# A graph network on one core: the rows sorted by source are laid out by rank across all rooms, and eight tiles of each room are read back earlier

## The chip, the core and the metric

The kernel runs on one core of one Trainium2 chip. The metric is the device time of one execution in microseconds; less is better. TensorE is called PE here, VectorE DVE, ScalarE ACT, GpSimd POOL and SyncE SP, as in the profile.

## What is computed

A gated graph layer is followed by an edge-feature layer, over 6250 nodes and 106,250 directed edges (sorted by `dst`), all with 128 features:

```
att = sigmoid(x[src] @ W_att[:d] + x[dst] @ W_att[d:] + b_att)
aggregated = segment_sum((x[src] @ W_msg + b_msg) * att, dst)
h_new = GRU(aggregated, x); batch norm over the nodes
x = layernorm(x + that)
agg_in = segment_sum(edge_features, dst); agg_out = segment_sum(edge_features, src)
new = x @ W_node.T + agg_in @ W_in.T + agg_out @ W_out.T + glob @ W_glob.T + bias
x = layernorm(x + new)
```

The part that the change is about is `agg_out`: a sum of edge rows by *source*, while the edges arrive sorted by destination.

## The kernel before, in words

**Rooms, chunks, tiles.** The nodes are cut into 49 rooms (`NB`) of 128; the last room has 106. The edges come in 104 chunks (`NC`) of 1024, each 8 tiles of 128 rows. A row is 132 floats: 128 features, the node's number inside its room, and padding, 528 bytes.

**Sorting by source.** SP loads a chunk (`load_next`) into one of 5 slots of `ea_all`; POOL writes the key and scatters the chunk's 8 tiles to the DRAM tensor `by_src`, one indirect DMA (L530) for each tile, 832 in all. Where a row goes is worked out on DVE and PE for four chunks at a time (`find_onehot`, `rank`, `find_ranks`, `find_rows`): its rank among the edges of its room. Each room has 12 tiles of rows in one region and 7 in a second, which is zeroed first and used from chunk 56 on; later, `by_src` is read room by room. A slot is loaded again only when the chunk five before has been scattered.

**The panels.** The first segment sum is made from dense counts. 45 panels of 140 destination nodes, 7 units each, 315 units. In a unit PE makes counts from one-hots (`count`, L1345), DVE makes the one-hots (L963) and multiplies the counts into sigmoids that ACT has made (`weigh`, L975), and PE sums the panel before with the message table (`sum_panel`, L1354). Beside that, every 3.65 units, one chunk's edges are summed by destination (`find_in`, `sum_in`, `add_in`), straight from the slot in `ea_all`; 13 chunks are left over for the node update. Every engine runs its instructions in program order, and the order among these pieces is written out by hand (`sums_at`, `quads_at`, `groups_at`).

**The node update** (GRU) has 25 steps of 250 nodes. PE makes six products (`gru_gates`, L1385 to L1388), ACT two sigmoids, DVE `gru_pre`, ACT a tanh, DVE `gru_mix` with the batch statistics. One chunk sum stands behind every third step, four behind the last. Then DVE counts whether any edge found no place; if so, a slow general path would be taken. For these data it is not, since every room's count lies inside the limits (the largest room has 2270 edges).

**The tail.** When the last scatter has landed, SP reads `by_src` back by rooms (`load_back`): 12 and 7 tiles a room, two room slots in `ea_all`. DVE compares the keys with 0 to 127 into one-hots (`find_back`, L1147), PE multiplies 19 tiles by them (`sum_back`, L1438), ACT copies the sum into `acc_out` (L659). 13 rooms are done first, and then three beside each group `g` of four rooms for which y is made, turned (L1449), projected (`project`, L1459 to L1461), normalised and stored.

## Time and profile before

| what | us |
|---|---|
| median of three runs | 1563.71 (1562.94 to 1566.05) |
| the profiled execution's own time | 1561.96 |
| its span, first to last instruction | 1560.1 |
| PE busy in the span | 1314.4 (84%) |
| DVE busy | 1230.1 (79%) |
| POOL busy | 973.1 (62%) |
| ACT busy | 771.8 (49%) |

Busy shares are means over stages that differ: panels up to about 1062 us, the node update from 1092 to 1200, and the read-back from 1248 to the end. What a stage is worth has to be read in that stage.

### The profile page before, as it was taken

Reading aid. Unit: us, or ns where it says so; the run is one execution under the profiler, and the core shown is the slowest. Engines: PE = TensorE matmul, PEld = TensorE weight load, DVE = VectorE, ACT = ScalarE, POOL = GpSimd, SP = SyncE. Lnnn points to the kernel's source line nnn. Section 1 sums busy time; section 2 is a strip of 40 time slices with the busy share of each in tenths; the row PEclk is TensorE's granted clock in tenths of the full one; section 3 lists DMA queues with packets and bytes.
Section 4 is the critical chain, followed back from the end, with each engine's and each line's share of the span. In section 5 each row is a group of like instructions: output and inputs, shape, how many; then the busy total and the mean of one; then the engine's idle time right before and its main releaser. Section 6 shows DMA issues by size and latency. Waiting matters only on the chain.

```text
span 1560.1 us, 28581 instructions
## 1 busy us (share of the span) xinstructions
PE 1314.4 (84%) x10341; PEld 1236.7 (79%) x10341; DVE 1230.1 (79%) x2140; ACT 771.8 (49%) x2467; POOL 973.1 (62%) x964
## 2 busy tenths in 40 slices
PE   2679899989989998988989998896887267889986
PEld 2668889988888898887988888886776267889986
DVE  9679999999989999978998899891566144677765
ACT  0077677767767777766766677660222000112112
POOL 2778788888788888887887888777777700000000
PEclk9859999999999999999999999998898589999999
DMA  5397555555556543333333333336432166667764
GB/s 175 91 230 177 148 136 137 152 135 141 141 144 159 136 129 102 93 96 98 103 96 105 100 94 108 96 107 233 132 107 91 56 227 214 220 223 230 242 214 134
DMA packets 224418, 224.29 MB, mean 144 GB/s; under 512 B 21372, under 2 KB 196866, under 8 KB 223762
## 3 DMA queue, kind: packets, MB, share of 16 engines
q1 hardware_dynamic: 182644, 151.52, 34.0%
q0 software_dynamic: 27264, 57.60, 11.9%
q10 hardware_dynamic: 14366, 13.30, 3.6%
q8 instruction: 84, 1.38, 0.4%
q14 instruction: 60, 0.49, 0.1%
HBM read 133.25 MB, written 89.09 MB: 143 GB/s over the span
## 4 chain that ended last, share of the span: by engine, by line
POOL 57%; issue 17%; PE 12%; DMA 6%; DVE 5%; SPq 1%; ACT 0%; POOLq 0%; DVEq 0%
POOL by_src L530 54%; PE ps L1438 9%; DMA ea_all<-by_src 6%; DVE hot L1147 2%; POOL ea_all L506 2%; PE ps L1312 1%; SPq L418 1%; PE ps L1298 1%; PE ps L1461 1%; PE ps L1459 1%; PE ps L1460 1%; SPq L420 1%; POOL fetched_src L499 0%; POOL fetched_dst L497 0%; DVE col L725 0%
## 5 line engine op out<-in xcount | busy, mean ns | idle before, releaser
L530 POOL DMA_INDIRECT by_src<-ea_all,scatter_all x832 | 912.9, 1097 | 259.6 <-issue 239.1
L561 ACT ACTIVATE panels<-b_ring,table_all 128x140 f32<-128x140 f32 x2205 | 680.2, 397 | 278.6 <-PE ps L1354 278.6
L1354 PE MATMUL ps<-panels,table_all 128*128 128x140 f32 x4410 | 586.3, 288 | 22.0 <-ACT agg_ring L571 22.0
L1354 PEld LDWEIGHTS ps<-panels,table_all 128*128 128x128 f32 x4410 | 554.9, 194 | 28.5 <-issue 26.7
L975 DVE TENSOR_TENSOR panels<-panels,ps 128x980 f32<-128x980 f32 x315 | 363.9, 1166 | 63.9 <-PE ps L1345 35.2
L963 DVE TENSOR_TENSOR hots_all<-tab_all 128x1968 bf16<-128x1968 bf16 (+1 forms) x316 | 280.8, 928 | 0.0
L1268 PE MATMUL ps<-hot,ea_all 128*128 128x72 f32 x1664 | 226.0, 295 | 43.2 <-DVE acc_in L991 24.2
L1268 PEld LDWEIGHTS ps<-hot,ea_all 128*128 128x128 f32 x1664 | 216.5, 211 | 57.8 <-issue 33.7
L1345 PE MATMUL ps<-hots_all 128*128 128x245 bf16 x1260 | 188.1, 274 | 45.9 <-DVE panels L975 45.6
L1438 PE MATMUL ps<-hot,ea_all 128*128 128x128 f32 x1176 | 145.6, 282 | 62.0 <-DVE hot L1147 56.1
L1438 PEld LDWEIGHTS ps<-hot,ea_all 128*128 128x128 f32 x1176 | 138.5, 196 | 68.6 <-DVE hot L1147 30.0
L1147 DVE TENSOR_TENSOR hot<-ps,ea_all 128x1536 f32<-128x1536 f32 x49 | 86.1, 1757 | 123.9 <-DMA ea_all<-by_src 98.3
L1345 PEld LDWEIGHTS ps<-hots_all 128*128 128x128 bf16 x1260 | 119.8, 100 | 70.2 <-issue 56.9
L659 ACT ACTIVATE table_all<-ps 128x128 f32<-128x128 f32 x49 | 13.6, 277 | 245.1 <-PE ps L1438 245.1
L1438 PE MATMUL ps<-ranks_all,ea_all 128*128 128x128 f32 x686 | 84.6, 276 | 0.0
L1438 PEld LDWEIGHTS ps<-ranks_all,ea_all 128*128 128x128 f32 x686 | 80.6, 192 | 0.0
L981 DVE TENSOR_TENSOR hot<-ps,rel 128x576 f32<-128x576 f32 x104 | 77.5, 746 | 0.0
L1029 DVE SCALAR_TENSOR_TENSOR tab_all<-ps,b_hh_sb,tab_all 128x250 f32<-128x250 f32 x25 | 11.9, 476 | 59.4 <-ACT tab_all L626 58.2
L824 DVE TENSOR_TENSOR ranks_all<-onehot,ps 128x1568 f32<-128x1568 bf16 x26 | 46.3, 1781 | 8.7 <-PE ps L1286 8.7
L626 ACT ACTIVATE tab_all<-ps,b_gate 128x250 f32<-128x250 f32 x25 | 11.7, 469 | 83.3 <-PE ps L1388 58.7
L1147 DVE TENSOR_TENSOR ranks_all<-ps,ea_all 128x896 f32<-128x896 f32 x49 | 52.4, 1070 | 0.0
L991 DVE TENSOR_TENSOR acc_in<-acc_in,ps 128x72 f32 x104 | 22.6, 217 | 30.5 <-PE ps L1268 30.5
(208 smaller groups left out, 947.4 us busy)
## 6 DMA issues: line engine op xcount, KB each, us to landing
ea_all<-in_edge_attr SPq DMA_DIRECT2D x104, 512.0 KB, 4.7
ea_all<-by_src SPq DMA_DIRECT2D x49, 792.0 KB, 4.4
ea_all<-by_src SPq DMA_DIRECT2D x49, 462.0 KB, 4.5
by_src<-zero SPq DMA_DIRECT2D x42, 528.0 KB
by_src<-ea_all,scatter_all POOLq DMA_INDIRECT x832
messages<-table_all SPq DMA_DIRECT2D x1, 3168.0 KB
b_ring<-b_dram ACTq DMA_DIRECT2D x45, 70.0 KB, 3.4
agg_dram<-agg_ring ACTq DMA_DIRECT2D x44, 70.0 KB
```

What stands on the lines that cost most here:

```text
L506: nc.gpsimd.tensor_copy(ea[:, s, :, P], low[:, c]).then_inc(key_made, 1)
L530: pool.indirect_dma_start(by_src if c >= LATE_CHUNK else by_src[0:REST], bass.IndirectOffsetOnAxis(ap=scatter_all[:, c, j:j + 1], axis=0), ...
L561: last = nc.scalar.activation(panel[u % 2][:, h], b_ring[:, u % B_RING], ACT.Sigmoid, bias=table[:, h, P:P + 1])
L824: v.tensor_tensor(ranks.rearrange("p (k j) b -> p k j b", j=TPC), by_chunks, rank_bank.unsqueeze(2).to_broadcast([P, SLOTS, TPC, NB]), ALU ...
L963: last = v.tensor_tensor(o.rearrange("p w (q t) -> p w q t", t=2), no.rearrange("p (q t) -> p q t", t=2).unsqueeze(1).to_broadcast([P, BAT ...
L975: v.tensor_tensor(o, o, c_bank[n % 2].rearrange("p w (h d) -> p w h d", d=WT), ALU.mult).then_inc(weighted, 1)
L981: v.tensor_tensor(in_hot[:, c % 2], numbers[:, 0:SPAN].unsqueeze(1).to_broadcast([P, TPC, SPAN]), rel[:, c].unsqueeze(2).to_broadcast([P, ...
L1147: v.tensor_tensor(back_hot[half], every(numbers, n), tiles(rows[:, :, P], n), ALU.is_equal).then_inc(back_hot_made, 1)
L1268: last = mm(bank, values[:, j, 0:P], weights[:, j, :], start=(j == 0), stop=(j == n - 1))
L1345: last = mm(c_bank[n % 2][:, w], lo_hot[k % 2][:, at], q_hot[k % 2][:, at, 0:HQ], start=True, stop=True)
L1354: last = mm(agg_bank, table[:, h, 0:P], panel[uu % 2][:, h], start=(h == 0), stop=(h == NB - 1))
L1438: last = mm(out_bank[b % 2], back_rows[:, b % 2, FULL_TILES * half + j, 0:P], back_hot[half][:, j], start=first, stop=end)
```

## The change

Rows are placed by rank across all rooms: rank r of room b is row 49 r + b behind a short trash region, so that tile t of all rooms is one block of DRAM. Rows without a place go to rows in front, one for each partition. Four neighbouring rooms can be loaded by one transfer in pieces of 2112 bytes (`back_units`, three slots of 16 tiles). The last room's ranks start two tiles in.

The first eight tiles of each of the 48 other rooms are read back before the tail, in 24 pairs of rooms and two loads a pair (numbered `e`, 0 to 47): 26 beside panels 32 to 44, 22 beside steps 0 to 21 of the node update. ACT issues the loads and waits ahead of the first until chunks 0 to 59 are scattered; DVE compares (`find_early`), PE multiplies 8 tiles (`sum_early`), ACT copies two rooms' sums (`keep_early`) and stores them to `early_dram`. After the node update they are loaded into `acc_out`. The tail adds the other 11 tiles of each room, four rooms in one PSUM bank, with DVE's `keep_out`. `find_rows` has fewer steps.

```diff
+EARLY_TILES = 8
...
+EARLY_CHUNK = 60
+
+LAST_TILE = 2
+
+EARLY_PANEL = 32
+BACK_TILES = 4
+BACK_SLOTS = 3
+BACK_ROWS = 16
...
-EARLY_WINDOWS = 13
-TAIL_WINDOWS = 3
+GROUPS_FIRST = 2
...
-    FULL_ROWS = FULL_TILES * P
-    REST_ROWS = REST_TILES * P
-    TRASH = NB * FULL_ROWS
-    REST = TRASH + SLOTS * CHUNK
+    EARLY = EARLY_TILES * P * NB
+    REST = FULL_TILES * P * NB
+    TRASH = WINDOW_TILES * P * NB
+
+    OWN = TPC * NB
+    BASE = P * OWN
+    PAIRS = (NB - 1) // 2
+    PAIRS_BESIDE = PANELS - EARLY_PANEL
...
+        early_rows = ea_all[:, EA * TPC:].rearrange("p (s j) f -> p s j f", j=TPC)
+        back_rows = ea_all[:, 0:BACK_SLOTS * BACK_ROWS].rearrange("p (s r) f -> p s r f", r=BACK_ROWS)
...
+        early_hot = hot_all[:, 2 * TPC * SPAN:].rearrange("p (j f) -> p j f", f=P)
...
+        early_bank, beside_bank = ps[:, 4, PN:PN + 2 * P], ps[:, 4, 0:PN + 2 * P]
...
+        back_units = [(g, g * GROUP, GROUP, t, min(t + BACK_TILES, WINDOW_TILES))
+                      for g in range(NG) for t in range(EARLY_TILES, WINDOW_TILES, BACK_TILES)]
+        middle = (LAST_TILE + WINDOW_TILES) // 2
+        back_units += [(NG, NB - 1, 1, LAST_TILE, middle), (NG, NB - 1, 1, middle, WINDOW_TILES)]
+        units_of = [[i for i, unit in enumerate(back_units) if unit[0] == g] for g in range(NG + 1)]
...
+            sp.wait_ge(early_summed, 2 * PAIRS)
+
+            def load_back(i):
+                g, b, n, first, end = back_units[i]
+                s = i % BACK_SLOTS
+                if i >= BACK_SLOTS:
+                    sp.wait_ge(back_used, i - BACK_SLOTS + 1)
+                rows = by_src[BASE:].rearrange("(t p b) f -> p t (b f)", p=P, b=NB)[:, first:end, b * ROW:(b + n) * ROW]
+                sp.dma_start(back_rows[:, s, 0:n * (end - first)].rearrange("p (t b) f -> p t (b f)", b=n), rows).then_inc(back_loaded[s], 16)
...
+            def load_early(e):
+                s, k = e % 2, e // 2
+                if e >= 2:
+                    act.wait_ge(early_summed, e - 1)
+                else:
+                    for q in range(EA):
+                        act.wait_ge(scattered[q], 16 * TPC * len(range(q, EARLY_CHUNK, EA)))
+                rows = by_src[BASE:BASE + EARLY].rearrange("(t p b) f -> p t (b f)", p=P, b=NB)
+                act.dma_start(early_rows[:, s].rearrange("p (t b) f -> p t (b f)", b=2),
+                              rows[:, 4 * s:4 * s + 4, 2 * k * ROW:(2 * k + 2) * ROW]).then_inc(early_loaded[s], 16)
+
+            def keep_early(k):
+                act.wait_ge(early_summed, 2 * k + 2)
+                act.wait_ge(early_stored, 16 * (k + 1))
+                nc.scalar.activation(early_ring[:], early_bank, ACT.Copy).then_inc(early_kept, 1)
+
+            def store_early(k):
+                act.wait_ge(early_kept, k + 1)
+                act.dma_start(early_dram[:, 2 * k * P:2 * (k + 1) * P], early_ring[:]).then_inc(early_stored, 16)
...
+                if uu >= EARLY_PANEL - 1 and m in (4, 5):
+                    load_early(2 * (uu + 1 - EARLY_PANEL) + m - 4)
+                if uu >= EARLY_PANEL and m == UNITS - 1:
+                    act.wait_ge(part_summed, NPARTS * uu)
+                    keep_early(uu - EARLY_PANEL)
                 if uu >= 1 and m == UNITS - 1:
                     keep_agg(uu - 1)
+                if uu >= EARLY_PANEL and m == UNITS - 1:
+                    store_early(uu - EARLY_PANEL)
...
+            gru_gates(0, first_gru)
+            for t in range(GS):
+                e = 2 * PAIRS_BESIDE + t
+                if e + 2 < 2 * PAIRS:
+                    load_early(e + 2)
+                if e < 2 * PAIRS and e % 2 == 1:
+                    keep_early(e // 2)
+                if t + 1 < GS:
+                    gru_gates(t + 1, first_gru)
+                if e < 2 * PAIRS and e % 2 == 1:
+                    store_early(e // 2)
+                gru_new(t, first_gru)
+            act.wait_ge(early_stored, 16 * (PAIRS + 1))
+            act.wait_ge(part_summed, NPARTS * PANELS)
+            act.dma_start(acc_out, early_dram).then_inc(acc_out_back, 16)
...
             def find_rows(i):
-                late = SLOTS * i >= LATE_CHUNK
+                c = SLOTS * i
+                most = (TRASH if c >= LATE_CHUNK else REST) - OWN
                 dve.wait_ge(place_step, place_steps[0])
+                v.scalar_tensor_tensor(place[:], place[:], float(BASE + most), place[:], ALU.is_lt, ALU.mult).then_inc(*place_done())
+                dve.wait_ge(place_step, place_steps[0])
+                if c >= EARLY_CHUNK:
+                    v.scalar_tensor_tensor(place[:], place[:], float(BASE + EARLY), place[:], ALU.is_ge, ALU.mult).then_inc(*place_done())
+                    dve.wait_ge(place_step, place_steps[0])
                 dve.wait_ge(own_made, i + 1)
-                v.tensor_tensor(place[:], place[:], own[:], ALU.add).then_inc(*place_done())
-                dve.wait_ge(place_step, place_steps[0])
-                limit = FULL_ROWS + REST_ROWS if late else FULL_ROWS
-                v.tensor_scalar(four(placed, i), place[:], float(limit), None, ALU.is_lt)
-                if late:
-                    v.tensor_scalar(beyond[:], four(bucket, i), float(REST_ROWS - FULL_ROWS), float(REST - FULL_ROWS), ALU.mult, ALU.add)
-                v.scalar_tensor_tensor(moved[:], four(bucket, i), float(FULL_ROWS), place[:], ALU.mult, ALU.add).then_inc(*place_done())
-                dve.wait_ge(place_step, place_steps[0])
-                v.scalar_tensor_tensor(four(placed, i), four(bucket, i), 0.0, four(placed, i), ALU.is_ge, ALU.mult)
-                if late:
-                    v.scalar_tensor_tensor(beyond[:], place[:], float(FULL_ROWS), beyond[:], ALU.is_ge, ALU.mult)
-                v.tensor_tensor(moved[:], moved[:], trash[:], ALU.subtract).then_inc(*place_done())
-                dve.wait_ge(place_step, place_steps[0])
-                if late:
-                    v.tensor_tensor(moved[:], moved[:], beyond[:], ALU.add).then_inc(*place_done())
-                    dve.wait_ge(place_step, place_steps[0])
-                v.tensor_tensor(moved[:], moved[:], four(placed, i), ALU.mult).then_inc(*place_done())
-                dve.wait_ge(place_step, place_steps[0])
-                v.tensor_tensor(four(scatter_all, i), moved[:], trash[:], ALU.add).then_inc(scatter_idx_made, 1)
+                v.scalar_tensor_tensor(four(scatter_all, i), place[:], aside[:, 0:1], own[:], ALU.max, ALU.add).then_inc(scatter_idx_made, 1)
...
+            def find_early(e):
+                dve.wait_ge(early_loaded[e % 2], 16 * (e // 2 + 1))
+                if e >= 1:
+                    dve.wait_ge(early_summed, e)
+                v.tensor_tensor(early_hot, every(numbers), tiles(early_rows[:, e % 2, :, P]), ALU.is_equal).then_inc(early_hot_made, 1)
...
+                if n // UNITS >= EARLY_PANEL and n % UNITS in (0, 2):
+                    find_early(2 * (n // UNITS - EARLY_PANEL) + n % UNITS // 2)
...
+            find_early(2 * PAIRS_BESIDE)
             gru_pre(0, first_gru)
             for t in range(GS):
                 if t + 1 < GS:
                     late_sums(t + 1)
                     gru_pre(t + 1, first_gru)
+                if 2 * PAIRS_BESIDE + t + 1 < 2 * PAIRS:
+                    find_early(2 * PAIRS_BESIDE + t + 1)
                 gru_mix(t, first_gru)
...
+            def find_back(i):
+                g, b, n, first, end = back_units[i]
+                rows = n * (end - first)
+                if i >= 2 and i - 2 == units_of[back_units[i - 2][0]][-1]:
+                    keep_out(back_units[i - 2][0])
+                dve.wait_ge(back_loaded[i % BACK_SLOTS], 16 * (i // BACK_SLOTS + 1))
+                if i >= 2:
+                    dve.wait_ge(back_used, i - 1)
+                v.tensor_tensor(back_hot[i % 2][:, 0:rows], every(numbers, rows), tiles(back_rows[:, i % BACK_SLOTS, 0:rows, P], rows),
+                                ALU.is_equal).then_inc(back_hot_made, 1)
+
+            def keep_out(g):
+                if g == 0:
+                    dve.wait_ge(acc_out_back, 16)
+                dve.wait_ge(back_used, units_of[g][-1] + 1)
+                nodes = group_nodes(g)
+                v.tensor_tensor(acc_out[:, nodes], acc_out[:, nodes], out_bank[g % 2][:, 0:nodes.stop - nodes.start], ALU.add
+                                ).then_inc(out_kept, 1)
...
+            def begin(bank):
+                mm(bank, zero_b[0:1, 0:P], zero_b[0:1, 0:1].to_broadcast([1, bank.shape[1]]), start=True, stop=False)
+
+            def sum_early(e):
+                s, k = e % 2, e // 2
+                if s == 0 and k >= 1:
+                    pe.wait_ge(early_kept, k)
+                if s == 0 and k >= PAIRS_BESIDE:
+                    begin(early_bank)
+                pe.wait_ge(early_hot_made, e + 1)
+                for j in range(TPC):
+                    w = j % 2
+                    last = mm(early_bank[:, w * P:(w + 1) * P], early_rows[:, s, j, 0:P], early_hot[:, j], start=False,
+                              stop=(k >= PAIRS_BESIDE and s == 1 and j == TPC - 1))
+                last.then_inc(early_summed, 1)
...
+                if uu >= EARLY_PANEL and m in (1, 3):
+                    sum_early(2 * (uu - EARLY_PANEL) + m // 2)
...
+                if 2 * PAIRS_BESIDE + t < 2 * PAIRS:
+                    sum_early(2 * PAIRS_BESIDE + t)
```

**PE in the node update.** From before, the second and third step; w_ih and w_hh are the gates' weights, `ps<-hot,ea_all` is a chunk sum:

```order
L1385 MATMUL ps<-panels,w_ih_sb 128x250
L1386 MATMUL ps<-panels,w_hh_sb 128x250
L1385 MATMUL ps<-panels,w_ih_sb 128x250
L1386 MATMUL ps<-panels,w_hh_sb 128x250
L1387 MATMUL ps<-panels,w_ih_sb 128x250
L1388 MATMUL ps<-panels,w_hh_sb 128x250
L1385 MATMUL ps<-panels,w_ih_sb 128x250 [waits gate_made,pre_step]
L1386 MATMUL ps<-panels,w_hh_sb 128x250
L1385 MATMUL ps<-panels,w_ih_sb 128x250
L1386 MATMUL ps<-panels,w_hh_sb 128x250
L1387 MATMUL ps<-panels,w_ih_sb 128x250
L1388 MATMUL ps<-panels,w_hh_sb 128x250
```

And of the change, the last gate product of step 1, the early sum behind it, and the gates and sum of step 2:

```order
L1461 MATMUL ps<-panels,w_hh_sb 128x250
L1401 MATMUL ps<-hot_all,ea_all 128x128 [waits early_hot_made]
L1401 MATMUL ps<-hot_all,ea_all 128x128 x7
L1458 MATMUL ps<-panels,w_ih_sb 128x250 [waits gate_made,pre_step]
L1459 MATMUL ps<-panels,w_hh_sb 128x250
L1458 MATMUL ps<-panels,w_ih_sb 128x250
L1459 MATMUL ps<-panels,w_hh_sb 128x250
L1460 MATMUL ps<-panels,w_ih_sb 128x250
L1461 MATMUL ps<-panels,w_hh_sb 128x250
L1390 MATMUL ps<-zero 128x256 [waits early_kept]
L1401 MATMUL ps<-hot_all,ea_all 128x128 [waits early_hot_made]
L1401 MATMUL ps<-hot_all,ea_all 128x128 x7
```

Where gates followed gates, each step's six products are now followed by a product of eight tiles (L1401) that waits for DVE's comparison, and in every second step by a starting product (L1390).

**DVE in the node update.** Before, `gru_mix` of step 0, `gru_pre` of step 2, and the first of `gru_mix` of step 1:

```order
L1036 TENSOR_TENSOR tab_all<-panels,tab_all 128x250 [waits new_made]
L1039 TENSOR_TENSOR tab_all<-tab_all 128x250 [waits gate_made,mix_step]
L1041 TENSOR_TENSOR panels<-tab_all 128x250 [waits mix_step]
L1043 BN_STATS stats<-panels 128x6 [waits mix_step]
L1029 SCALAR_TENSOR_TENSOR tab_all<-ps,b_hh_sb,tab_all 128x250 [waits gate_made]
L1031 TENSOR_TENSOR tab_all<-tab_all,ps 128x250 [waits pre_step]
L1036 TENSOR_TENSOR tab_all<-panels,tab_all 128x250 [waits new_made]
L1039 TENSOR_TENSOR tab_all<-tab_all 128x250 [waits gate_made,mix_step]
```

And of the change; L1033 is the comparison of `find_early`, L1082 and L1084 are `gru_pre`, L1089 to L1096 `gru_mix`:

```order
L1033 TENSOR_TENSOR hot_all<-ps,ea_all 128x1024 [waits early_summed,early_loaded1]
L1089 TENSOR_TENSOR hots_all<-panels,hots_all 128x250 [waits new_made]
L1092 TENSOR_TENSOR hots_all<-hots_all 128x250 [waits gate_made,mix_step]
L1094 TENSOR_TENSOR panels<-hots_all 128x250 [waits mix_step]
L1096 BN_STATS stats<-panels 128x6 [waits mix_step]
L1082 SCALAR_TENSOR_TENSOR hots_all<-ps,b_hh_sb,hots_all 128x250 [waits gate_made]
L1084 TENSOR_TENSOR hots_all<-hots_all,ps 128x250 [waits pre_step]
L1033 TENSOR_TENSOR hot_all<-ps,ea_all 128x1024 [waits early_summed,early_loaded0]
L1089 TENSOR_TENSOR hots_all<-panels,hots_all 128x250 [waits new_made]
```

The comparison stands between the next step's `gru_pre` and this step's `gru_mix`, and waits for the sum before it on PE.

**PE in the tail.** Before, two rooms of a group (12 and 7 tiles each, the one-hots in two arrays) behind the projection, and the next turning of y:

```order
L1438 MATMUL ps<-hot,ea_all 128x128 [waits back_hot_made,out_kept]
L1438 MATMUL ps<-hot,ea_all 128x128 x11
L1438 MATMUL ps<-ranks_all,ea_all 128x128 [waits back_hot_made]
L1438 MATMUL ps<-ranks_all,ea_all 128x128 x6
L1438 MATMUL ps<-hot,ea_all 128x128 [waits back_hot_made,out_kept]
L1438 MATMUL ps<-hot,ea_all 128x128 x11
L1438 MATMUL ps<-ranks_all,ea_all 128x128 [waits back_hot_made]
L1438 MATMUL ps<-ranks_all,ea_all 128x128 x6
L1449 MATMUL ps<-ident,panels 128x128 [waits y_stats_made,y_made]
L1449 MATMUL ps<-ident,panels 128x128 x3
```

And of the change:

```order
L1512 MATMUL ps<-hot_all,ea_all 128x128 [waits back_hot_made]
L1512 MATMUL ps<-hot_all,ea_all 128x128 x15
L1512 MATMUL ps<-ranks_all,ea_all 128x128 [waits back_hot_made]
L1512 MATMUL ps<-ranks_all,ea_all 128x128 x11
L1522 MATMUL ps<-ident,panels 128x128 [waits y_stats_made,y_made]
L1522 MATMUL ps<-ident,panels 128x128 x3
L1390 MATMUL ps<-zero 128x512 [waits out_kept]
L1512 MATMUL ps<-hot_all,ea_all 128x128 [waits back_hot_made]
```

The three times 19 tiles of three rooms in a group step have become 16, 16 and 12 tiles of four rooms (L1512), with one starting product of 512 columns (L1390) ahead of the first.

## Rows read from the trace of the kernel before

**Rows 1.** The page's chain that ended last: shares of the span by engine
```profile
POOL 57%; issue 17%; PE 12%; DMA 6%; DVE 5%; SPq 1%; ACT 0%; POOLq 0%; DVEq 0%
```

**Rows 2.** Busy time by stretch: from:to, length, each engine (instructions), PEclk, DMA share, GB/s
```profile
760.00:1040.00 280.00, 254.65 (x2097) 239.69 (x2097) 251.52 (x386) 194.94 (x638) 224.20 (x220) 0.98 0.34 100
1092.00:1200.00 108.00, 91.56 (x444) 80.16 (x444) 67.28 (x165) 30.60 (x75) 84.46 (x93) 0.90 0.37 113
1200.00:1248.00 48.00, 16.16 (x74) 15.07 (x74) 7.68 (x21) 1.58 (x2) 35.91 (x38) 0.50 0.19 61
1333.00:1546.00 213.00, 193.45 (x1683) 189.06 (x1684) 152.35 (x353) 37.43 (x105) 0.00 (x0) 1.00 0.68 220
```

**Rows 3.** In order of time, 1200 to 1256: start, length, instruction, [idle before, releaser]
```profile
1200.11 0.42 DVE L1043 BATCH_NORM_STATS2 stats<-panels 128x6 f32<-128x250 f32 x1
...
1222.40 0.09 DVE L1138 MEMSET place<- 128x32 f32 x1 [1.38 <-issue]
...
1225.52 0.80 PE L1465 MATMUL ps<-w_glob_sb,vecs 128*128 128x128 f32 x2 [4.86 <-issue]
...
1245.78 0.96 POOL L530 DMA_INDIRECT by_src<-ea_all,scatter_all  x1 [0.30 <-issue]
1248.22 0.36 SPq L459 DMA_DIRECT2D ea_all<-by_src  x1
...
1255.91 4.81 PE L1438 MATMUL ps<-hot,ea_all 128*128 128x128 f32 x24 [29.16 <-DVE hot L1147]
```

**Rows 4.** In order of time, PE in the tail
```profile
1333.00 0.63 PE L1449 MATMUL ps<-ident,panels 128*128 128x128 f32 x4 [2.04 <-DVE panels L1152]
...
1444.88 2.84 PE L1438 MATMUL ps<-hot,ea_all 128*128 128x128 f32 x24
1447.56 1.73 PE L1438 MATMUL ps<-ranks_all,ea_all 128*128 128x128 f32 x14
...
1545.73 0.27 PE L1449 MATMUL ps<-ident,panels 128*128 128x128 f32 x1
```

**Rows 5.** DVE's groups by form, 1250 to 1560: count, busy us, mean ns, idle before
```profile
L1147 DVE TENSOR_TENSOR hot<-ps,ea_all 128x1536 f32<-128x1536 f32 x49 | 86.1, 1757 | 123.9 <-DMA ea_all<-by_src 98.3 <-PE ps L1438 25.7
L1147 DVE TENSOR_TENSOR ranks_all<-ps,ea_all 128x896 f32<-128x896 f32 x49 | 52.4, 1070 | 0.0
...
L1152 DVE TENSOR_TENSOR panels<-tab_all,panels 128x512 f32<-128x512 f32 x12 | 8.1, 683 | 0.0
```

**Rows 6.** Waits, 760 to 1060: who waited for whom, us, times, longest
```profile
PE ps L1268 <- DMA ea_all<-in_edge_attr: 9.8, 9, 2.1
...
PE ps L1354 <- ACT agg_ring L571: 7.8, 7, 1.7
```

**Rows 7.** Busy time up to 760 of L530 alone, up to 778 of L1354 alone
```profile
0.00:760.00 760.00, 539.09 (x480) 0.95 0.53 137
...
0.00:778.00 778.00, 402.11 (x3035) 380.40 (x3036) 0.95 0.52 136
```

**Rows 8.** In order of time, the end of the panels and the node update
```profile
1065.91 3.69 PE L1268 MATMUL ps<-hot,ea_all 128*128 128x72 f32 x16 [3.57 <-DMA ea_all<-in_edge_attr]
...
1092.46 1.17 PE L1385 MATMUL ps<-panels,w_ih_sb 128*128 128x250 f32 x2 [9.85 <-DMA panels<-agg_dram]
...
1134.36 1.98 PE L1268 MATMUL ps<-hot,ea_all 128*128 128x72 f32 x16 [1.80 <-DVE acc_in L991]
1136.17 0.64 PE L1385 MATMUL ps<-panels,w_ih_sb 128*128 128x250 f32 x2
...
1138.75 0.59 PE L1385 MATMUL ps<-panels,w_ih_sb 128*128 128x250 f32 x2
...
1138.95 0.47 ACT L626 ACTIVATE tab_all<-ps,b_gate 128x250 f32<-128x250 f32 x1 [4.67 <-PE ps L1388]
...
1139.96 0.41 DVE L1031 TENSOR_TENSOR tab_all<-tab_all,ps 128x250 f32<-128x250 f32 x1
```

More of the change, by code:

```diff
@@ L48 @@
 FETCHES = 3
+GROUPS_KEPT = 4
 B_RING = 3
@@ L694, in _ @@
             for g in range(NG + 4):
-                for n, b in enumerate(windows_at(g)):
-                    keep_out(b)
-                    if n == 0 and g <= NG:
-                        find_y_std(g)
-                if not windows_at(g) and g <= NG:
+                if g <= NG:
                     find_y_std(g)
@@ L1208, in _ @@
             v.bn_aggr(bn[:, 0:2], stats[:]).then_inc(bn_made[0], 1)
-            for half in range(2):
-                find_back(0, half)
+            find_back(0)
             dve.wait_ge(bias_ps_made, 1)
@@ L1352, in sum_panel @@
                         pe.wait_ge(agg_kept, uu)
+                    if uu + 1 >= EARLY_PANEL:
+                        begin(beside_bank if uu + 1 < PANELS else agg_bank)
                 for h in range(PARTS_AT[m], PARTS_AT[m + 1]):
-                    last = mm(agg_bank, table[:, h, 0:P], panel[uu % 2][:, h], start=(h == 0), stop=(h == NB - 1))
+                    last = mm(agg_bank, table[:, h, 0:P], panel[uu % 2][:, h], start=(h == 0 and uu + 1 < EARLY_PANEL),
+                              stop=(h == NB - 1))
                 last.then_inc(part_summed, 1)
@@ L1405, in _ @@
             pe.wait_ge(in_added, NC)
-            for k in range(3):
-                last = mm(left_ps, n_left[:, k:k + 1], ones[:, 0:1], start=(k == 0), stop=(k == 2))
+            for k in range(2):
+                last = mm(left_ps, n_left[:, k:k + 1], ones[:, 0:1], start=(k == 0), stop=(k == 1))
             last.then_inc(left_counted, 1)
```

241 lines of the change are left out of this document (100 added, 141 removed).

## The prediction, made before the changed kernel ran

> **What bounds the kernel now.** I read the chain of waits first: it runs through GpSimd's scatters for most of the span, and ends in a sequence of read-back, comparison and product [rows 1]. So there are two stages whose length counts: up to the end of the scatters, and the tail after it. The windows then show how full each engine is: in the panels PE and DVE are both about 90% busy, in the node update PE 85%, and between 1200 and 1248 us PE is nearly idle: there the program waits for the last scatters [rows 2]. The order in time gives the slack. The node update's last statistics start at 1200.11; four late sums follow, DVE passes the branch at 1222.40, and PE's first instruction behind it is at 1225.52; the last scatter is issued at 1245.78 and the first read-back at 1248.22 [rows 3]. I take 1225.5 as the time at which the read-back could have begun but for the scatters: the slack is 22.7 us. Whatever lengthens panels or node update beyond that is paid in full.
>
> In the tail PE is 91% busy [rows 2]. It multiplies 49 x 19 = 931 tiles. Twelve group steps lie between the first and the last turning of y, 1333.00 and 1545.73: 17.73 us each. In one step 57 tiles are multiplied; 12 of them take 2.68 us from start to start, so 0.223 us each [rows 4]. That is 12.7 us, and 5.0 us remain for everything else.
>
> **What leaves the tail.** 24 pairs of rooms give 16 tiles each, 384 of 931. The new tail, piece by piece: first load to first product 8.3 us (7.7 now, and the comparison of 16 tiles instead of 12 is 0.6 longer); 88 tiles of groups 0 and 1 at the rate at which 13 rooms, 247 tiles, went from 1255.91 to 1333.00, 0.312 us a tile, 27.5; ten steps of 44 tiles, 44 x 0.223 + 5.0 = 14.8, 148; the step of the last room with 17 tiles 8.8; one step without tiles 5.0; the end as before 14.4 (1545.73 to 1560.1). Sum 212 against 311.9 now, a gain of 100. A group's sums now go through one addition of 128x512 on DVE (0.68 us for that shape [rows 5]) ahead of its projection, twelve times; half of it I count as seen, 4 us. **Tail: -96.** Bounds: PE's work alone, 384 x 0.223, is 86; if the transfers set the pace, 384 tiles of 67.6 KB are 26 MB, at 220 GB/s [rows 2] 118. I stay near the first, since PE is 91% busy there and the transfers take only 0.68 of the DMA engines.
>
> **What the panels get.** 26 sums of 8 tiles at 1.79 us are 46.5 us of PE, and 13 starting products of 396 columns, at the price of the 245-column product scaled, about 0.17 each, 2.2 more: 48.7. Part is free: in 760 to 1060 PE stood 9.8 us for edges whose load waits for scatters, and 3.6 us once more at 1065.9 [rows 6, 8]; a loop that falls behind GpSimd no longer waits for it. The copy of early sums, 0.47 us like a sigmoid of 128x250, stands on ScalarE ahead of the copy for which PE already waits (7.8 us in 7 waits [rows 6]): half of 13 x 0.47, 3 us. **Panels: +38.** DVE gets 26 comparisons of 1.21 us (two measured sizes, 1070 ns at 896 and 1757 at 1536 elements [rows 5], give 1.073 ns an element), 31 us, and sheds about six small steps in each late ranking; from 251.5 of 280 us it stays below PE. The placing of rows and the shorter `find_rows` cost nothing else while GpSimd sets the scatters' pace. Bounds: 20, if the sums fill all PE idleness of the thirteen panels (25.3 us in 760 to 1040) and the 3.6; 55, if nothing is hidden.
>
> The first early load stands in ScalarE's order behind the part after which 3024 records of L1354 are done; 3035 are done at 778 us, while the 480 scatters that it waits for are issued by 760 [rows 7]. 18 us of distance: no stall. Scatters themselves slow a little beside the longer panels; not on the path.
>
> **What the node update gets.** Here the order decides. In the order of before PE runs ahead: six gate products, the next six, and DVE follows. Now each of steps 0 to 21 has a sum behind its gates. Its one-hot has a single buffer, and `find_early(t+1)` stands on DVE behind `gru_pre(t+1)`, which needs ScalarE's sigmoid of gates t+1. Behind the waiting sum on PE stand the gates of t+2; nothing can run ahead. The length of one turn from the rows: gates start 1136.17, sigmoid 1138.95, DVE's second step on it ends at 1140.37, then the comparison 1.21 and the sum 1.79: 4.20 + 1.21 + 1.79, less a start of the comparison 0.07 before that end as in the next such step, 7.15 us [rows 8]. The gates themselves are 2.58 us (1136.17 to 1138.75), so PE stands some 2.8 us in every turn. ScalarE's load and copy fit beside the gates. Sum: 22 x 7.15 = 157; eight chunk sums at 1.8 (1134.36 to 1136.17) 14; the last three steps and the last chunk sum 12; slow start and last mix 6: 190 us. Before it was 108 (1092.46 to 1200.11 + 0.42).
>
> To that comes the clock. In 1092 to 1200 the granted clock is 0.90 [rows 2], one fifth of the time at 1.2 GHz, with PE 85% busy: 9 us lost over the nine waits before its chunk sums, such as the 1.80 us before 1134.36, 1 us a wait. There are 22 waits now, longer, with 4.3 us of work between them in place of some 9. I take 1.3 us each, 29. **Node update: +111.** Bounds: +82, if the clock never falls; +198, if PE is at 1.2 GHz throughout, a turn then being 11.5 us.
>
> The Trainium skill (TensorE: Matmul & The Clock Gate, HAM oscillation) describes short bursts with waits between them of which every one starts at the low clock. By that rule every turn would go toward its upper bound, up to 1681 us in all; by the windows above only some waits cost a stretch, which gives 1594. The trace speaks half for it: the gates at 1092.46 take 1.17 us a pair after a wait, those at 1136.17 only 0.64 after another [rows 8].
>
> The reload of the sums (3.2 MB) is issued at the update's end, beside four late sums of about 4 us, and is hidden.
>
> **Sum.** Against the profiled span 1560.1: +38 + 111 - 22.7 - 96 = +30, 1590.4. The profiled execution's own time is 1561.96, and the median of the runs 1563.71, 3.6 us above the span: **1594 us**.
>
> **The rivals.**
> - *The clock holds.* PE stays at 2.4 GHz through the update, +82: 38 + 82 - 22.7 - 96 = +1, 1565 us. For it: nine waits cost little before. Against it: waits more than twice as many. Chance 0.10, half of it within 0.2%.
> - *The turn is shorter: faster.* Place: PE before each early sum. If comparison and gates overlapped, as PE runs ahead of DVE today, a turn would be PE's work, 2.58 + 1.79; the update would be 22 x 4.4 + 14 + 12 + 6 + 13 for waits as before, 142, and 38 + 34 - 22.7 - 96 = -47: 1517 us, with the runs' 3.6. It decides at an update of 189 us, a turn of 7.1 without clock loss: below it the kernel is faster. For it: PE and DVE overlap across steps now. Against it: the order above. With every shortening short of this (panels at their lower bound, the tail by its bytes) 0.15.
> - *Every turn at 1.2 GHz.* 38 + 198 - 22.7 - 96: +117, 1681 us; with half of the turns so, 1623. Chance 0.10. Against it: PE came back to full speed within a few us at 1092.
> - *The scatters still end last.* Panels and update would have to grow by less than 22.7 us together; then the tail's gain is whole, 1468 us. Only the panels' share is more than that. Chance 0.03.
> - *The change doesn't do what it says:* the fallback for rooms that are over or under their limits. It would cost milliseconds; with about 2170 edges a room against 2432 rows and 1250 against 1024 after 60 chunks, I give it nothing.
>
> **How the numbers follow.** The forecast's case has 0.62, and its own range is 1572 to 1622. The rest as above. 1548 to 1640 leaves out the case of the scatters, some two thirds of the shorter turn's and the upper half of the slow one's. Faster by over 0.2% (about what a measurement of this kernel tells from no change) has 0.15 + 0.03 + 0.03 = 0.21, within it 0.06, slower 0.73.
>
> **What would show it.** In the profile of the changed kernel: the chain no longer on GpSimd's scatters before the tail but on PE, DVE and ScalarE of the update; PE's idleness before L1401 released by DVE L1033, near 2.8 us in 22 waits; the last scatter issued near 1250 and the first read-back near 1375; a granted clock between 0.75 and 0.9 in the update; group steps near 15 us; the last panel done near 1121. I am wrong if the update lasts under 190 us, or if a group step stays above 16.5 us because 2112-byte pieces load more slowly.

## The result, and the profile after

The changed kernel takes **1551.55 us** (median of six runs, 1549.27 to 1577.41) beside 1564.29 us for the kernel before on the same chip: a ratio of 0.9915, 95% interval 0.9888 to 0.9943. A second set of runs gave 0.9912 (0.9878 to 0.9947). Runs that were disturbed, such as the one of 1577.41, are left out of all ratios, but not of the medians. It is faster, by 0.85%; 1594 us and "slower" had been forecast. The profiled execution took 1551.77 us; its span, first to last instruction, is 1550.0.

The chain of waits of the changed kernel (the work that ended last, followed back), shares of the span:

```profile
PE 39%; POOL 34%; issue 11%; DVE 8%; ACT 3%; DMA 2%; SPq 1%; DVEq 0%; ACTq 0%; POOLq 0%
```

GpSimd's share fell from 57% [rows 1] and PE leads now: the chain leaves the scatters in the late panels and stays with PE, as forecast. Four points cut the span into the stages of the forecast. The changed kernel's timeline (start, duration, engine, line, operation, and in brackets the engine's idle time before it and what ended it), PE at the end of the panels and the start of the node update:

```profile
1098.43 11.95 PE L1424 MATMUL ps<-panels,table_all 128*128 128x140 f32 x98
1118.35 1.17 PE L1458 MATMUL ps<-panels,w_ih_sb 128*128 128x250 f32 x2 [7.97 <-DMA panels<-agg_dram]
```

the last scatter, and the first read-back:

```profile
1326.15 0.97 POOL L550 DMA_INDIRECT by_src<-ea_all,scatter_all  x1 [0.31 <-issue]
...
1347.78 1.92 SPq L485 DMA_DIRECT2D ea_all<-by_src  x2
```

and the tail on PE (L1512 is the sum, L1522 the turning of y, one per group of rooms):

```profile
1355.47 2.93 PE L1512 MATMUL ps<-hot_all,ea_all 128*128 128x128 f32 x12 [5.92 <-DVE hot_all L1196]
...
1381.55 1.09 PE L1522 MATMUL ps<-ident,panels 128*128 128x128 f32 x4 [1.99 <-DVE panels L1210]
...
1412.80 0.60 PE L1522 MATMUL ps<-ident,panels 128*128 128x128 f32 x4
1426.71 0.60 PE L1522 MATMUL ps<-ident,panels 128*128 128x128 f32 x4
1440.47 0.60 PE L1522 MATMUL ps<-ident,panels 128*128 128x128 f32 x4
```

One row more bounds the update, the statistics of its 25 steps (first and last start at the end of the numbers):

```profile
L1096 DVE BATCH_NORM_STATS2 stats<-panels x25: 420/421/423, 1133.4 to 1323.8; 128x6 f32<-128x250 f32 x25
```

| stage | before | after | difference | forecast |
|---|---|---|---|---|
| start of the node update | 1092.46 | 1118.35 | +25.9 | +38 |
| node update, to the last statistics' end | 108.1 | 205.8 | +97.8 | +111 |
| from there to the first read-back | 47.7 | 23.6 | -24.1 | -22.7 |
| first read-back to the end of the span | 311.9 | 202.2 | -109.7 | -96 |
| sum | 1560.1 | 1550.0 | -10.1 | +30 |

(Before: [rows 3, 4, 8].) Each stage went the way that the forecast said, and each was better than forecast. The windows (busy time and count of each engine, then granted clock, DMA share, GB/s) show the late panels, the middle of the update, and the middle of the tail of the changed kernel:

```profile
760.00:1040.00 280.00, 263.52 (x2164) 250.80 (x2165) 237.88 (x317) 174.18 (x566) 222.99 (x225) 0.96 0.50 149
1150.00:1300.00 150.00, 106.62 (x587) 94.56 (x587) 65.90 (x130) 24.20 (x60) 61.05 (x66) 0.89 0.40 119
1400.00:1500.00 100.00, 99.67 (x844) 95.51 (x843) 83.95 (x203) 18.34 (x45) 0.00 (x0) 0.99 0.69 221
```

Against [rows 2]: PE's idle time in the late panels fell from 25.3 to 16.5 us; in the middle of the update PE is busy only 71%, at a clock of 0.89 of full speed; in the middle of the tail it is idle 0.3% of the time, where it was 9%.

The update's turn, by the timeline of the changed kernel (POOL and weight loads left out):

```profile
1167.80 2.05 PE L1401 MATMUL ps<-hot_all,ea_all 128*128 128x128 f32 x16 [2.66 <-DVE hot_all L1033]
...
1169.68 0.59 PE L1458 MATMUL ps<-panels,w_ih_sb 128*128 128x250 f32 x2
...
1172.42 0.47 ACT L674 ACTIVATE hots_all<-ps,b_gate 128x250 f32<-128x250 f32 x1 [1.68 <-PE ps L1461]
...
1172.92 0.48 DVE L1082 SCALAR_TENSOR_TENSOR hots_all<-ps,b_hh_sb,hots_all 128x250 f32<-128x250 f32 x1 [2.70 <-ACT hots_all L674]
...
1173.43 0.42 DVE L1084 TENSOR_TENSOR hots_all<-hots_all,ps 128x250 f32<-128x250 f32 x1
1173.77 1.22 DVE L1033 TENSOR_TENSOR hot_all<-ps,ea_all 128x1024 f32<-128x1024 f32 x1
...
1175.04 1.16 PE L1401 MATMUL ps<-hot_all,ea_all 128*128 128x128 f32 x8 [2.45 <-DVE hot_all L1033]
```

From sum to sum this is 7.24 us: gates, sigmoid, DVE's two steps, comparison, sum, one behind the other. 7.15 had been worked out. It is a turn at full clock; others are longer.

### The profile page after: what moved, and what is told of

The parts are those of the page before. It is cut to its first block, busy times and chain, and to the rows that moved or that the text cites. A ratio compares the mean times of both kernels' runs of the same rounds, so it can differ in the third digit from the quotient of the medians.

```text
span 1550.0 us, 28472 instructions
## 1 busy us (share of the span) xinstructions
PE 1335.5 (86%) x10377; PEld 1252.2 (81%) x10377; DVE 1213.8 (78%) x1989; ACT 767.8 (50%) x2442; POOL 966.1 (62%) x964
## 3 DMA queue, kind: packets, MB, share of 16 engines
q10 hardware_dynamic: 43310, 45.61, 10.9%
## 4 chain that ended last, share of the span: by engine, by line
PE 39%; POOL 34%; issue 11%; DVE 8%; ACT 3%; DMA 2%; SPq 1%; DVEq 0%; ACTq 0%; POOLq 0%
POOL by_src L550 32%; PE ps L1424 10%; PE ps L1512 7%; PE ps L1401 7%; PE ps L1320 4%; ACT panels L581 2%; DVE hot_all L1033 2%; PE ps L1413 2%; PE ps L1458 1%; DMA ea_all<-by_src 1%; PE ps L1459 1%; POOL ea_all L526 1%; SPq L447 1%; PE ps L1363 1%; DVE hots_all L1082 1%
## 5 line engine op out<-in xcount | busy, mean ns | idle before, releaser
L1320 PE MATMUL ps<-hot_all,ea_all 128*128 128x72 f32 x1664 | 223.5, 293 | 24.4 <-DMA ea_all<-in_edge_attr 12.2
L1320 PEld LDWEIGHTS ps<-hot_all,ea_all 128*128 128x128 f32 x1664 | 216.4, 210 | 33.2 <-issue 17.8
L1401 PE MATMUL ps<-hot_all,ea_all 128*128 128x128 f32 x768 | 109.0, 302 | 53.8 <-DVE hot_all L1033 53.8
L1401 PEld LDWEIGHTS ps<-hot_all,ea_all 128*128 128x128 f32 x768 | 101.8, 213 | 60.1 <-DVE hot_all L1033 60.0
L1082 DVE SCALAR_TENSOR_TENSOR hots_all<-ps,b_hh_sb,hots_all 128x250 f32<-128x250 f32 x25 | 11.9, 477 | 128.5 <-ACT hots_all L674 128.3
L1025 DVE TENSOR_TENSOR hot_all<-ps,rel 128x576 f32<-128x576 f32 x104 | 77.5, 746 | 0.0
L1512 PE MATMUL ps<-hot_all,ea_all 128*128 128x128 f32 x544 | 70.1, 290 | 6.1 <-DVE hot_all L1196 5.9
L1512 PEld LDWEIGHTS ps<-hot_all,ea_all 128*128 128x128 f32 x544 | 67.3, 205 | 8.9 <-DVE hot_all L1196 8.4
L1512 PE MATMUL ps<-ranks_all,ea_all 128*128 128x128 f32 x546 | 66.8, 281 | 2.9 <-DVE ranks_all L1196 2.8
L1512 PEld LDWEIGHTS ps<-ranks_all,ea_all 128*128 128x128 f32 x546 | 64.1, 196 | 5.4 <-DVE ranks_all L1196 5.4
L1033 DVE TENSOR_TENSOR hot_all<-ps,ea_all 128x1024 f32<-128x1024 f32 x48 | 58.4, 1217 | 12.7 <-PE ps L1401 12.7
L739 ACT ACTIVATE hots_all<-hots_all 128x128 f32<-128x128 f32 x49 | 20.3, 482 | 71.1 <-DVE hots_all L1262 71.1
L1196 DVE TENSOR_TENSOR hot_all<-ps,ea_all 128x2048 f32<-128x2048 f32 (+2 forms) x19 | 39.0, 2055 | 15.4 <-DMA ea_all<-by_src 9.3
```

What stands on the lines that cost most here:

```text
L1025: v.tensor_tensor(in_hot[:, c % 2], numbers[:, 0:SPAN].unsqueeze(1).to_broadcast([P, TPC, SPAN]), rel[:, c].unsqueeze(2).to_broadcast([P, ...
L1033: v.tensor_tensor(early_hot, every(numbers), tiles(early_rows[:, e % 2, :, P]), ALU.is_equal).then_inc(early_hot_made, 1)
L1196: v.tensor_tensor(back_hot[i % 2][:, 0:rows], every(numbers, rows), tiles(back_rows[:, i % BACK_SLOTS, 0:rows, P], rows), ALU.is_equal).th ...
L1320: last = mm(bank, values[:, j, 0:P], weights[:, j, :], start=(j == 0), stop=(j == n - 1))
L1401: last = mm(early_bank[:, w * P:(w + 1) * P], early_rows[:, s, j, 0:P], early_hot[:, j], start=False, stop=(k >= PAIRS_BESIDE and s == 1 a ...
L1512: last = mm(out_bank[g % 2][:, w * P:(w + 1) * P], back_rows[:, i % BACK_SLOTS, j, 0:P], back_hot[i % 2][:, j], start=False, stop=(i == un ...
```

## The experiments

All ratios are against the kernel before on the same chip. Kernels that ran on different chips are compared by these ratios. Stages are read from the one profiled execution of each run.

**1. The comparison ahead of the steps on the sigmoid.** `find_early(t+1)` needs only its load and a free one-hot, not the gates.

```diff
                 if t + 1 < GS:
                     late_sums(t + 1)
+                    if 2 * PAIRS_BESIDE + t + 1 < 2 * PAIRS:
+                        find_early(2 * PAIRS_BESIDE + t + 1)
                     gru_pre(t + 1, first_gru)
-                if 2 * PAIRS_BESIDE + t + 1 < 2 * PAIRS:
-                    find_early(2 * PAIRS_BESIDE + t + 1)
```

> Theory A (serial order on DVE): in the node update the next comparison stands behind both steps on the sigmoid, so gates, sigmoid, DVE and sum follow one another, 7.24 us a turn. With the comparison ahead of these steps it runs beside the gates; a turn becomes PE's own work, 4.4 to 4.8 us, PE's idle time before the early sum falls from 53.8 us to under 5, the update from 205.8 to 145 us, and the whole to about 1491 us. Theory B (the clock or PE's work sets the turn, not the order): within 10 us of 1552. Between them: if the last scatter, issued at 1326 now, does not come earlier with the update, the read-back starts there, about 1530 us.

Measured: 1477.91 us, ratio 0.9467 (0.9415 to 0.952); again, on another chip, 1480.12 us, 0.9465 (0.9432 to 0.9498). PE's waits in the update and up to the read-back (us in total, times, longest), first of the changed kernel, then of this one:

```profile
PE ps L1401 <- DVE hot_all L1033: 53.8, 21, 2.8
```

```profile
PE ps L1401 <- DVE hot_all L1033: 3.7, 7, 0.6
```

and this kernel's timeline over one step with a chunk sum behind it, and its window of the whole update:

```profile
1204.89 1.22 DVE L1033 TENSOR_TENSOR hot_all<-ps,ea_all 128x1024 f32<-128x1024 f32 x1
1205.16 0.58 PE L1461 MATMUL ps<-panels,w_hh_sb 128*128 128x250 f32 x2
1205.78 0.47 ACT L674 ACTIVATE hots_all<-ps,b_gate 128x250 f32<-128x250 f32 x1 [3.51 <-PE ps L1461]
...
1206.17 2.05 PE L1401 MATMUL ps<-hot_all,ea_all 128*128 128x128 f32 x16 [0.42 <-DVE hot_all L1033]
1206.29 0.48 DVE L1082 SCALAR_TENSOR_TENSOR hots_all<-ps,b_hh_sb,hots_all 128x250 f32<-128x250 f32 x1 [0.17 <-ACT hots_all L674]
```

```profile
1121.00:1258.00 137.00, 128.05 (x813) 114.86 (x814) 93.50 (x190) 34.82 (x86) 94.34 (x103) 0.97 0.63 192
```

The comparison now runs beside the gates, the sum begins before DVE's first step on the sigmoid, and PE is busy 93% of the update. It lasts 134.4 us (1121.35 to 1255.3 + 0.42) instead of 205.8. Two lines in another order are worth 70 us (1550.12 against 1480.12 us, both on one chip), about five times what the whole change brought. Theory A holds; it had expected 1491 us and 145 for the update, and part of what it missed may be the clock, which is back as well (0.97).

**2. Early sums beside the panels alone.** `PAIRS` 12 instead of 24 and `EARLY_PANEL` 33, so that 24 rooms are read early, all beside the panels and none beside the update (the conditions that leave out the other rooms are not shown).

```diff
-    PAIRS = (NB - 1) // 2
+    PAIRS = 12
-EARLY_PANEL = 32
+EARLY_PANEL = 33
```

> Early sums for 24 of the 48 rooms, the ones beside the panels; the other rooms are read back whole in the tail (same result). Theory A: the node update falls back to 108 to 112 us, the scatters' end near 1250 sets the start of the read-back again, the tail grows by 192 tiles x 0.223 = 43 us to 245: about 1498 us. Theory B (sums beside the panels cost as much as those in the update): panels and tail give about 1530 us or more.

Measured: 1507.80 us, ratio 0.9673 (0.9629 to 0.9717). The update lasts 107.9 us (1125.1 to 1232.6 + 0.42), as before the change; the last scatter starts at 1248.6, the read-back at 1256.5, and the tail is 248.9 us against 245 forecast. The expectation had the scatters' end set the read-back again; it did not, since the read-back starts 8 us after the last scatter, but 23.4 us after the update's end, as it does in the changed kernel (23.6). So half of the change gives nearly four times its gain, and the other half, as written, costs 38 us by the ratios. With the better order of experiment 1 that second half brings 30 us instead.

**3. The layout alone.** `PAIRS` 0, `EARLY_PANEL` 45: no early sum (the conditions that go with it are not shown).

> The new layout, the shorter find_rows, loads of four rooms by three slots, but no early sum at all: all 931 tiles in the tail (same result). If the layout alone is worth something: panels end 8 us earlier than in the kernel before, which the scatters' end hides (read-back from 1245 to 1250 us), and the tail is 202 + 384 x 0.223 = 288 us instead of 312: about 1540 us. If the layout is worth nothing and all of the gain comes from early sums: 1562 us.

Measured: 1554.04 us, ratio 0.9961 (0.9936 to 0.9986), between the two numbers. The read-back starts at 1257.6, the tail is 293.1 us where the kernel before has 311.9, though the products are the same but for two tiles. So the new read-back as a whole is worth 19 us: loads of four rooms, three slots, and one bank for four rooms with DVE's addition in place of ScalarE's copies. This run does not tell these apart. The read-back waits for the scatters again, which end 9 us later than before the change (last one 1255.1 against 1245.8). The profile shows where that began: at 108.9 us, before the panels, one scatter waited 10.9 us for the load of its edges, against 0.3 us in the kernel before and in the changed one, and no such wait came after it. The update starts at 1096.3, not 8 us before 1092.46. In its panels PE waited 31.3 us for edges, whose loads wait for scatters, against 18.8 us in the kernel before and 12.2 in the changed one: without early sums the panels ran up against the scatters. Why that one load came late stays open; I have one profile of this kernel.

**4. Two slots for the read-back.** `BACK_SLOTS` 2 instead of 3, the change's order otherwise.

> Two slots for the read-back instead of three, all else as in the changed kernel. If the third slot is what took the group step from my 14.8 to the measured 13.8 us: steps of 14.8 us, waits of DVE for loads in the tail above 10 us, 1564 us in all. If loads were never late in these steps: within 3 us of 1552.

Measured: 1626.15 us, ratio 1.0427 (1.0383 to 1.0471): 80 us slower than the changed kernel by the ratios, 75 by the medians. The tail is 266.8 us (1352.7 to 1619.5) against 202.2. DVE's waits in it, and four turnings of y:

```profile
DVE hot_all L1196 <- DMA ea_all<-by_src: 55.3, 13, 8.1
DVE hots_all L1233 <- PE ps L1534: 29.7, 9, 4.6
DVE ranks_all L1196 <- DMA ea_all<-by_src: 21.2, 10, 4.9
```

```profile
1451.42 0.60 PE L1522 MATMUL ps<-ident,panels 128*128 128x128 f32 x4
1472.09 0.60 PE L1522 MATMUL ps<-ident,panels 128*128 128x128 f32 x4
1493.37 0.60 PE L1522 MATMUL ps<-ident,panels 128*128 128x128 f32 x4
1512.45 0.60 PE L1522 MATMUL ps<-ident,panels 128*128 128x128 f32 x4
```

Steps of about 20 us instead of 13.8, 76.5 us of DVE's waits for loads instead of 20.0, and PE's clock falls with them:

```profile
1400.00:1600.00 200.00, 161.80 (x1211) 154.53 (x1210) 119.67 (x291) 25.69 (x63) 0.00 (x0) 0.88 0.49 155
```

The right theory, at six times its size. Loads of 16 tiles take 5.1 us here from issue to landing (with three slots too), and the 16 tiles' products 3.7 us. With two slots, no load is under way while one slot is multiplied and the other, already loaded, waits. How much of the 65 us in the tail is the lower clock, and not the waits themselves, was not separated.

**5. The shorter `find_rows` made long again.** Five chained additions of 128x32 into an unused tile.

```diff
                 dve.wait_ge(own_made, i + 1)
+                for k in range(5):
+                    v.tensor_tensor(moved[:], place[:], own[:], ALU.add).then_inc(*place_done())
+                    dve.wait_ge(place_step, place_steps[0])
```

> Five small chained additions of 128x32 into an unused tile are put into every find_rows of the changed kernel (same result), about 1.0 us of DVE and its waits for each four chunks, what the change took away there. If the shorter find_rows brings the panels on: the aggregate part ends 8 to 20 us later and the whole goes to 1560 or more. If DVE has room beside PE in the panels: within 4 us of 1551.6.

Measured: 1556.35 us, ratio 0.9955 (0.9929 to 0.9981); 0.4% above the changed kernel, near the limit of what can be told. So both ran again on one chip:

> The changed kernel once more, beside its padded copy on one chip, since 0.3% lie between them: 1551 us; theory A (DVE has room, the shorter find_rows is worth nothing): the two ratios agree within 0.15%; theory B (it is worth 5 us): this one is 0.3% below.

> The padded copy again. Theory A: within 0.15% of the changed kernel run beside it. Theory B: 0.3% above it, 1556 us.

Measured: 1550.12 us, 0.9912 (0.9878 to 0.9947), and 1556.34 us, 0.9936 (0.9913 to 0.996). The intervals overlap both times, but the ratios differ the same way twice, by 0.40% and 0.24% (6 and 4 us), and the profiles show the place: with padding the update starts at 1128.2 and 1127.1 us, in seven profiles of kernels with unpadded and otherwise equal panels at 1113.4 to 1123.3, mean 1119.7. PE's panel products up to 760 us, of the changed kernel and then of the padded one:

```profile
L1424 PE MATMUL ps<-panels,table_all x2976: 282/283/534, 116.8 to 758.3; 128*128 128x140 f32 x199
```

```profile
L1427 PE MATMUL ps<-panels,table_all x2909: 282/283/534, 118.3 to 759.9; 128*128 128x140 f32 x194
```

The lag is there before the first early sum. Up to that point nine kernels with unpadded panels are the same, and by 760 us they have done 2936 to 2976 of these products; the two padded ones have done 2909 and 2913. The kernel before had done 2940, and this compares it with the change directly: against a mean of 2963 it is 23 products behind, 5 us at the 0.22 us that one takes here from start to start. The spread of the nine, 40 products or 9 us, is as large as these differences, so a single profile doesn't size the term. What PE waited for in the panels, 118 to 1118 us, first in the changed kernel, then with padding:

```profile
PE ps L1413 <- DVE panels L1019: 22.4, 25, 3.5
...
PE ps L1320 <- DMA ea_all<-in_edge_attr: 12.2, 6, 5.3
```

```profile
PE ps L1416 <- DVE panels L1022: 36.5, 35, 4.6
```

14 us more of waits for DVE's products with the sigmoids (37.2 in the kernel before), while the waits for edges drop out of the first four: a slower loop gives part back there. Theory B, then. But the padding is longer than what it stands for: it adds 1.2 us to each `find_rows`, and the change had taken 0.8 to 1.0 us away. It costs 4 to 6 us of the whole and 8 of the update's start (1127.6 against 1119.7); the steps taken from `find_rows` were worth some 5 us.

**6. PE kept busy in its wait.** Five more products behind the gates of each of the 22 steps, into an unused bank.

```diff
                 gru_gates(t, first_gru)
                 if 2 * PAIRS_BESIDE + t < 2 * PAIRS:
+                    for _ in range(5):
+                        mm(ps[:, 6, 0:GW], w_ih_sb[:, 0:P], acc_x[:, t * GW:(t + 1) * GW], start=True, stop=True)
                     sum_early(2 * PAIRS_BESIDE + t)
```

> PE gets five extra 250-column products (2.15 us at full clock, into an unused bank, result unused) between the gates and the early sum of each of the 22 steps, where it waits 2.6 us a turn; DVE's order is the one of the changed kernel. If the clock costs the update about 15 us, as PE's busy time at the granted 0.89 gives, and the waits cause it: the clock in the update goes to 0.97 or more and the update from 206 to 192 us, 1538 us in all, with more work on PE. If the clock does not depend on the waits: 1552 us or more at 0.89.

Measured: 1536.26 us, ratio 0.9817 (0.9759 to 0.9875). PE's timeline over one turn (L1474 is the filling), and the window of the changed kernel's row above:

```profile
1170.79 2.05 PE L1401 MATMUL ps<-hot_all,ea_all 128*128 128x128 f32 x16 [0.55 <-DVE hot_all L1033]
...
1175.21 2.27 PE L1474 MATMUL ps<-panels,w_ih_sb 128*128 128x250 f32 x10
1177.42 0.28 PE L1390 MATMUL ps<-zero 1*128 1x256 bf16 x1
1178.04 2.05 PE L1401 MATMUL ps<-hot_all,ea_all 128*128 128x128 f32 x16 [0.34 <-DVE hot_all L1033]
```

```profile
1150.00:1300.00 150.00, 141.39 (x844) 124.97 (x844) 73.63 (x145) 27.00 (x67) 61.02 (x67) 1.00 0.42 123
```

The turn is still 7.25 us, since DVE's order has not changed, but the clock is 1.00 and the update 189.7 us. 110 useless products save 15 us. That is the price of the clock, shown and not only inferred: 16 us of the update (205.8 against 189.7).

**7. One panel earlier.** Experiment 1 with `EARLY_PANEL` 31.

> The better order of the update (comparison first), and the early sums begin one panel sooner, at panel 31: 28 beside panels and 20 in the update (same result). ScalarE's first early load then stands at about 750 us, before the 480 scatters it waits for are done (about 760). If that wait stalls the sigmoids behind it: panels 8 to 12 us longer, 1482 to 1488 us. If the sigmoids are far enough ahead: the two sums that move cost the same in either place, within 4 us of 1478.

Measured: 1480.42 us, ratio 0.9464 (0.9412 to 0.9517), the same as experiment 1 within its interval. ScalarE stands 3.92 us before 759.67, for the scatters:

```profile
759.22 0.41 ACTq L613 DMA_DIRECT2D ea_all<-by_src  x1
759.67 0.71 ACT L581 ACTIVATE panels<-b_ring,table_all 128x140 f32<-128x140 f32 x2 [3.92 <-DMA by_src<-ea_all,scatter_all]
```

This does reach PE: its starting product at 762.21 waits 4.10 us for ScalarE's copy behind these sigmoids. But the wait of 3.6 us for edges that experiment 1 has between 740 and 820 us is gone here, and PE's waits there come to 5.1 us, as in experiment 1 (5.0). The stall took the place of another wait.

**8. Four smaller slots**, run beside experiment 1 again.

```diff
-BACK_TILES = 4
-BACK_SLOTS = 3
-BACK_ROWS = 16
+BACK_TILES = 3
+BACK_SLOTS = 4
+BACK_ROWS = 12
```

> The better order of the update once more, beside the next kernel: 1478 us.

> The better order of the update, and the same read-back memory cut into four slots of 12 tiles instead of three of 16 (loads of 3, 3, 3 and 2 tiles for four rooms, four in place of three per group). If more loads under way help the tail: the first product 1 us earlier, a few us fewer waits, 1473 us. If PE is the bound there (busy 49.9 of 50 us in the middle of the tail): within 3 us of 1478.

Measured: 1478.51 us, 0.9452 (0.9419 to 0.9484), beside 1480.12 us, 0.9465, for experiment 1: no difference that can be told. With three slots of 16 tiles the loads have ceased to bound the middle of the tail; PE does, busy 99.7% of it. Four smaller slots start better and go on worse: from the first load to the first turning of y 29.6 us against 33.5, but then steps of 14.65 us against 13.75, with PE busy 94%. The two are 5.3 to 5.5% below the kernel before.

## Why the prediction was wrong

**The mechanisms were right in the main, and the sum lay close to zero.** Two large terms, +149 and -119, left +30. I put 0.62 on the case that contains this sum and its sign; the sizes of three terms carried an error larger than the sum. The median still lies inside the range given, near its lower end; the range was 92 us wide, and all three errors went the same way, so this is no merit of the sum. The steps that failed are the cost of the clock, the remainder beside the tail's products, and a term of DVE's set to nothing. The differences to the table add up: 12 us in the panels, 13 in the update, 1.4 at the hand-over, 14 in the tail, 40 in all.

- *"The placing of rows and the shorter `find_rows` cost nothing else while GpSimd sets the scatters' pace."* This step failed by some 5 us (experiment 5). It was a cost sized at nothing without asking for a gain: DVE is 90% full in the panels [rows 2], and PE waits there for what DVE makes, 37.2 us in the kernel before and 22.4 after, so DVE's steps are seen even though GpSimd ends last. The rest of the 12 us is not settled. The padded kernel's update starts 35 us after that of the kernel before, and I estimate 2 to 3 us of that as the padding's excess (1.2 us put in for 0.8 to 1.0 taken away), so the early sums would cost some 32 us against the +38. Experiment 3, read the other way, puts them at only 23, but its panels without early sums were held by the scatters, of which one had come 11 us late. And the start of the update differs by 10 us (1113.4 to 1123.3) between kernels whose panels are the same.
- *"I take 1.3 us each, 29."* The waits for the sums do cost clock, but 16 us, not 29 (experiment 6), about 0.7 us a wait. The row that I scaled from had 1 us a wait for nine waits; I raised it because the work between waits is shorter. That was a choice, and it accounts for all of the update's error. The turn itself, 7.15 us, measured 7.24, and the update without a loss of clock, 190 us, measured 189.7 in experiment 6.
- *"Ten steps of 44 tiles, 44 x 0.223 + 5.0 = 14.8."* Most of these steps took 13.75 us, so the remainder of 5.0 us is 4.0. I took it as fixed work beside the products, but in the kernel before part of it was PE waiting for one-hots, which waited for loads, and for ScalarE's copies. PE's waits for these from 1270 to 1530 us, before the change:

```profile
PE ps L1438 <- DVE hot L1147: 23.6, 19, 3.2
...
PE ps L1438 <- ACT table_all L659: 5.8, 13, 0.4
```

In the changed kernel only 2.8 us of such waits lie behind the first product, and PE's idle time in the middle of the tail went from 9% to 0.3%. Experiment 3 puts the new read-back as a whole at 19 us with all tiles in the tail; experiment 4 shows that it rests on the third slot, without which the tail is 65 us longer. What the single bank adds was not tried alone. All ten steps took 141.5 us (1381.55 to 1523.00) and not 138, since the second lasted 17.3, with one load 4.5 us late; that is 6.5 under the 148, and the 4 us set aside for DVE's additions are not seen on top of it. The opening (26.1 us for 88 tiles against 27.5) is another 1.4, and the remaining pieces bring 2 us together. I had read the slots as a possible loss (2112-byte pieces) and never as a gain.
- *The rival "the turn is shorter"* needed an update below 189 us to decide for faster. The update took 205.8 and the kernel was faster anyway, by the other two terms. As a statement on the order it was right about another kernel: "if comparison and gates overlapped" is experiment 1, and its 142 us for the update measured 134.
- *The signs in the profile*: PE's wait before L1401 was 2.6 us in 21 waits, 53.8 in all (forecast 2.8 in 22); the clock 0.89 (0.75 to 0.9); the first read-back 1348 (1375); the last panel done at 1110 (1121). The last scatter came at 1326 and not near 1250: GpSimd waits 88.7 us for edges, since the loads need slots whose chunk sums stand in the longer update. It cost nothing, since the read-back starts 22 us after it; in experiment 1 it came back to 1257.8.
- *The Trainium skill* (TensorE: Matmul & The Clock Gate, HAM oscillation) describes bursts of about 2 us between waits of some 3 to 5 us, where each burst starts at the low clock. The forecast took this for a rule on waits of 2.8 us, which are shorter than those of the Trainium skill. Applied so it was too dark: the waits here were 2.4 to 2.8 us, and the 16 products of an early sum took 2.05 us, the time at full clock (experiment 6), in 10 of the 22 sums, and 2.7 to 3.7 us in the other 12. The mean granted clock of 0.89 is nearly four fifths of the time at 2.4 GHz.
- *A reading of the rows.* PE was called nearly idle between 1200 and 1248 us; it was busy 16 of these 48 us [rows 2]. Nothing in the sum hangs on it, and the hand-over was forecast within 1.4 us.

## What to carry to other kernels

When the terms of a sum are each several times their total, the sign hangs on the least certain one: here the price of the clock, a remainder "beside the products" that was partly a wait, and a term set to zero. Before pricing an addition to a serial loop, look at which operand of the new instruction is late. If none is, place it ahead of the ones that wait; two lines moved were worth about five times the whole change. And count an extra buffer as a gain as well as a cost, wherever the profile shows an engine waiting for the transfers that it holds.

## What the runs showed of the hardware

A stage got shorter with more work in it: 110 extra products raised the granted clock from 0.89 to 1.00 between 1150 and 1300 us, and the kernel ran in 1536.3 us instead of 1551.6. The other surprise is how steep the slots are: in the middle of the tail three slots of 16 tiles, each loaded in about 5 us, leave PE 0.3% idle; two leave it 19% idle, at a clock of 0.88; four of 12 tiles give nothing more in the whole.
